# Four graph layers in one pass: residual by fp32 transposes, mask by two wide matmuls, neighbour projection first

## The edit

The first layer's residual is added from four fp32 transposes of `eb` into a bank of its own (use 7 of ring B), with a second VectorE addition, in place of eight identity matmuls inside the last feed-forward product (now use 8). The mask of the second layer's scores is written by one 512-column matmul a bank, ahead of both halves, in place of two of 256 columns. In the third layer the neighbour projection (`wm[..][:, 1]`) takes use 1 of ring D and the self projection use 2. The orders of all engines change.

```diff
 ORDER = {
-    "pe": "BABBDBCDADCBCCDACACBDADBCADAAADCCDBBAACAACBC",
-    "act": "DABCBABDCAACBCBADAADAABACDBADBDCDBDACACABBCAAACDAABCB",
-    "dve": "DCAADADBBDDBDBDAACCCCAACCBCBDDDAADAAAADADACBBBCBCCCBBDB",
-    "pool": "ABCBADCBABDAAABBC",
-    "sp": "XBBCDXD",
+    "pe": "BABBDBCADCDCBCDACABCBDADBDAACAABBAACAACDBCCDC",
+    "act": "BADCABDBCABCCAABDABABABDAADDBCDCAAAABBDAAACCACDCABCDB",
+    "dve": "DCAADADBBDDDBBDACACBCBACACCCADADBAADAAABABCBDBDCDCCBCBBD",
+    "pool": "ACBABDBCABADAABBC",
+    "sp": "BXCBDXD",
 }
...
-        RA, RB, RC, RD = ring("a", 0, 11), ring("b", 2, 8), ring("c", 4, 11), ring("d", 6, 10)
+        RA, RB, RC, RD = ring("a", 0, 11), ring("b", 2, 9), ring("c", 4, 11), ring("d", 6, 10)
...
 # vector, rest
                 RB.arrived(dve, g, 7)
+                dve.wait_ge(att_lo, g + 1)
                 RB.release(ve.tensor_tensor(y0, RB.bank(7)..., bc(b2_bc...), ALU.add), 7)
                 yield
                 RB.evacuated(dve, g, 7)
+                RB.arrived(dve, g, 8)
+                RB.release(ve.tensor_tensor(y0, RB.bank(8)..., y0, ALU.add), 8)
+                yield
+                RB.evacuated(dve, g, 8)
...
 # tensor, rest
+                for u in (4, 5):
+                    RB.evacuated(pe, g, u)
+                RB.acquire(pe, g, 7)
+                for t in range(T):
+                    for c in range(C):
+                        k = t * D + c * P
+                        last = te.transpose(RB.bank(7)[:, k:k + P], eb[:, c, t * P:t * P + P], ident32[:, :])
+                RB.filled(last, 7)
+                yield
                 pe.wait_ge(att_lo, g + 1)
                 RB.acquire(pe, g, 6)
...
-                RB.acquire(pe, g, 7)
+                RB.acquire(pe, g, 8)
                 for t in range(T):
-                    o = RB.bank(7)[:, t * D:t * D + D]
+                    o = RB.bank(8)[:, t * D:t * D + D]
                     cs = slice(t * P, t * P + P)
                     for c in range(C):
-                        if c == C - 1:
-                            for k in range(C):
-                                for s in range(2):
-                                    te.matmul(o[:, k * P:k * P + P], ott[s][:, k, cs], ident[:, :], start=False, stop=False)
                         last = mm3(o, [hdt[s][:, c, cs] for s in range(2)], [wf[s][:, 1, c, :] for s in range(2)],
                                    c == 0, c == C - 1)
...
 # tensor, dots
+                for b in range(2):
+                    te.matmul(RC.bank(4 + b).rearrange("p (m n) -> p m n", n=NODES), ident[:, :],
+                              bc(mask1..., [P, 2 * T * C, NODES]), start=True, stop=False)
                 for q in range(2):
                     if q == 1:
                         pe.wait_ge(s_half, 2 * g + 2)
-                    for b in range(2):
-                        te.matmul(RC.bank(4 + b)[:, q * G:q * G + G]..., ident[:, :],
-                                  bc(mask1..., [P, T * C, NODES]), start=True, stop=False)
...
 # tensor, last (vector, scalar and pool wait for the bank of the new numbers)
-                rows(RD, g, 1, xt2, [wm[s][:, 0] for s in range(2)], D)
+                rows(RD, g, 1, xt2, [wm[s][:, 1] for s in range(2)], D)
                 yield
-                rows(RD, g, 2, xt2, [wm[s][:, 1] for s in range(2)], D)
+                rows(RD, g, 2, xt2, [wm[s][:, 0] for s in range(2)], D)
                 yield
-                RD.evacuated(pe, g, 2)
+                RD.evacuated(pe, g, 1)
                 RD.acquire(pe, g, 3)
```

More of the change, by code:

```diff
@@ L559, in dots @@
                 if not first:
-                    RD.evacuated(pool, g - 1, 1)
+                    RD.evacuated(pool, g - 1, 2)
                 po.tensor_tensor(x2b, x2, bc(degb_bc[:, :].rearrange("p (a n) -> p a n", a=1), [P, T, D]),
@@ L752, in last @@
                 yield
-                RD.arrived(act, g, 2)
-                sc_.activation(mj[0][:, :, :], RD.bank(2).rearrange("p (t n) -> p t n", t=T), ACT.Copy).then_inc(mj_hi, 1)
+                RD.arrived(act, g, 1)
+                sc_.activation(mj[0][:, :, :], RD.bank(1).rearrange("p (t n) -> p t n", t=T), ACT.Copy).then_inc(mj_hi, 1)
                 yield
@@ L948, in rest @@
                 RB.evacuated(dve, g, 7)
+                RB.arrived(dve, g, 8)
+                RB.release(ve.tensor_tensor(y0, RB.bank(8).rearrange("p (t n) -> p t n", t=T), y0, ALU.add), 8)
+                yield
+                RB.evacuated(dve, g, 8)
                 yield from moments(ch, y0, st0, mv0, held0, var0_ready)
@@ L1015, in last @@
                 dve.wait_ge(mj_hi, g + 1)
-                RD.release(ve.tensor_tensor(mj[1][:, :, :], RD.bank(2).rearrange("p (t n) -> p t n", t=T),
-                                           mj[0][:, :, :].bitcast(F32), ALU.subtract), 2)
+                RD.release(ve.tensor_tensor(mj[1][:, :, :], RD.bank(1).rearrange("p (t n) -> p t n", t=T),
+                                           mj[0][:, :, :].bitcast(F32), ALU.subtract), 1)
                 yield
                 dve.wait_ge(x2b_ready, g + 1)
-                RD.arrived(dve, g, 1)
-                RD.release(ve.scalar_tensor_tensor(y2, RD.bank(1).rearrange("p (t n) -> p t n", t=T), deg[:, 0:1], x2b,
-                                                   ALU.mult, ALU.add), 1)
+                RD.arrived(dve, g, 2)
+                RD.release(ve.scalar_tensor_tensor(y2, RD.bank(2).rearrange("p (t n) -> p t n", t=T), deg[:, 0:1], x2b,
+                                                   ALU.mult, ALU.add), 2)
                 yield
-                RD.evacuated(dve, g, 1)
+                RD.evacuated(dve, g, 2)
                 RD.arrived(dve, g, 3)
@@ L1193, in rest @@
                 pe.wait_ge(hid_lo, g + 1)
-                RB.acquire(pe, g, 7)
+                RB.acquire(pe, g, 8)
                 for t in range(T):
-                    o = RB.bank(7)[:, t * D:t * D + D]
+                    o = RB.bank(8)[:, t * D:t * D + D]
                     cs = slice(t * P, t * P + P)
                     for c in range(C):
-                        if c == C - 1:
-                            for k in range(C):
-                                for s in range(2):
-                                    te.matmul(o[:, k * P:k * P + P], ott[s][:, k, cs], ident[:, :], start=False, stop=False)
                         last = mm3(o, [hdt[s][:, c, cs] for s in range(2)], [wf[s][:, 1, c, :] for s in range(2)],
                                    c == 0, c == C - 1)
-                RB.filled(last, 7)
+                RB.filled(last, 8)
             def cols(ring, g, u, src, ready):
@@ L1246, in dots @@
                     RC.acquire(pe, g, 4 + b)
+                for b in range(2):
+                    te.matmul(RC.bank(4 + b).rearrange("p (m n) -> p m n", n=NODES), ident[:, :],
+                              bc(mask1[:, :].rearrange("p (a n) -> p a n", a=1), [P, 2 * T * C, NODES]), start=True, stop=False)
                 for q in range(2):
@@ L1249, in dots @@
                         pe.wait_ge(s_half, 2 * g + 2)
-                    for b in range(2):
-                        te.matmul(RC.bank(4 + b)[:, q * G:q * G + G].rearrange("p (m n) -> p m n", n=NODES), ident[:, :],
-                                  bc(mask1[:, :].rearrange("p (a n) -> p a n", a=1), [P, T * C, NODES]), start=True, stop=False)
                     for t in range(T):
@@ L1262, in dots @@
                                     last = te.matmul(RC.bank(4 + b)[half, at_:at_ + NODES], q32[part, c, mine], k32[part, c, mine],
-                                                     start=False, stop=done)
+                                                     start=False, stop=done and q == 1)
                                     if done and s == 1 and q == 0:
```

## The computation

```python
# layer 0: 4-head graph attention, output attention, feed-forward
h   = elu(gat_heads(x, adj, W_heads, a_heads))
out = elu(gat_heads(h, adj, W_out, a_out))
y   = relu(out @ w1 + b1) @ w2 + b2 + out      # "+ out" is the residual of this change
L0  = layernorm(y) * gamma + beta
# layer 1: 8-head attention; scores = where(adj == 0, -inf, q k^T / sqrt(32))
L1  = softmax(scores) @ v @ Wo.T + bo
# layer 2: message passing
L2  = deg * (x @ Wi.T + b) + adj @ (x @ Wj.T)
# layer 3: single-head graph attention; output is [attention @ h, h]
```

## Baseline

| | before |
|---|---|
| median of 3 runs | 1546.06 us |
| the profiled execution's own time | 1546.16 us |
| its span in the profile | 1544.4 us |
| PE (matmul) busy | 1309.9 us, 85%, 14176 instructions |
| PE weight loads busy | 1185.5 us, 77% |
| VectorE (DVE) busy | 1033.8 us, 67% |
| ScalarE (ACT) busy | 889.7 us, 58% |
| GpSimd (POOL) busy | 630.1 us, 41% |
| PE busy from 700 to 1000 us | 276.5 of 300 us |
| granted TensorE clock, 200 to 1450 us | 1.00 |

### One profiled run, no edit

One profiled execution on the slowest core, in us unless ns is written; L12 is line 12 of the kernel. 1 busy time (PEld: TensorE's weight loads), 2 busy tenths in 40 slices (PEclk: granted clock), 3 DMA queues, 4 the chain that ended last, 5 costly groups with the idle time before them and its releaser, 6 DMA issues. The chain is left out here.

```text
span 1544.4 us, 40213 instructions
## 1 busy us (share of the span) xinstructions
PE 1309.9 (85%) x14176; PEld 1185.5 (77%) x14176; DVE 1033.8 (67%) x2588; ACT 889.7 (58%) x2794; POOL 630.1 (41%) x571
## 2 busy tenths in 40 slices
PE   0168999999999999999999999999999999999864
PEld 0057888888888888888888888888888888888763
DVE  4224677767776777776776777776777677777553
ACT  1234566666666666666666656666666666666421
POOL 2023444444445444444444544444344544444320
PEclk9998999999999999999999999999999999999875
DMA  4211110111111110111101111011111111010000
GB/s 114 81 31 32 36 42 21 42 42 42 36 34 42 39 42 25 36 42 42 42 27 42 39 42 36 25 42 42 42 34 36 42 39 42 19 42 24 24 13 16
DMA packets 68958, 59.33 MB, mean 38 GB/s; under 512 B 6625, under 2 KB 68513, under 8 KB 68801
## 3 DMA queue, kind: packets, MB, share of 16 engines
q1 hardware_dynamic: 68432, 58.22, 12.8%
q0 software_dynamic: 496, 0.73, 0.3%
HBM read 40.05 MB, written 8.39 MB: 31 GB/s over the span
## 5 line engine op out<-in xcount | busy, mean ns | idle before, releaser
L520 POOL TENSOR_TENSOR heads_lo<-work,heads_hi 128x512 fp32r<-128x512 f32 x128 | 164.3, 1294 | 122.7 <-ACT heads_hi L661 122.6
L667 ACT ACTIVATE work<-work,eps 128x2 f32<-128x2 f32 x160 | 47.3, 296 | 253.5 <-DVE work L842 253.5
L851 DVE TENSOR_SCALAR work<-work 128x256 f32<-128x256 f32 x320 | 144.2, 496 | 43.3 <-ACT work L669 40.7
L1068 PE MATMUL psum<-share,w_heads_hi 128*128 128x256 f32 x512 | 155.5, 304 | 15.3 <-DVE share L899 15.2
L906 DVE TENSOR_SCALAR work<-work 128x512 f32<-128x512 f32 x128 | 99.5, 777 | 80.5 <-ACT work L652 80.4
L1068 PE MATMUL psum<-w_out_hi,heads_hi 128*128 128x258 f32 x512 | 150.8, 294 | 0.1
L1070 PE MATMUL psum<-share,w_heads_lo 128*128 128x256 f32 x512 | 146.3, 286 | 0.0
L1069 PE MATMUL psum<-share,w_heads_hi 128*128 128x256 f32 x512 | 146.2, 285 | 0.0
L1069 PE MATMUL psum<-w_out_lo,heads_hi 128*128 128x258 f32 x512 | 144.7, 283 | 0.0
L1070 PE MATMUL psum<-w_out_hi,heads_lo 128*128 128x258 f32 x512 | 144.3, 282 | 0.0
L567 POOL TENSOR_TENSOR diag<-work,eye 128x128 f32<-128x128 f32 x32 | 12.8, 400 | 319.1 <-ACT work L765 319.1
(11 more groups left out here) (217 smaller groups left out, 4840.7 us busy)
## 6 DMA issues: line engine op xcount, KB each, us to landing
work<-x_dram SPq DMA_DIRECT2D x64, 256.0 KB, 2.9
work<-xT_dram SPq DMA_DIRECT2D x32, 256.0 KB, 3.2
x_swapped<-x_dram SPq DMA_DIRECT2D x64, 128.0 KB, 3.1
out_dram<-work SPq DMA_DIRECT2D x32, 256.0 KB, 2.2
wh_swapped<-wh SPq DMA_DIRECT2D x64, 64.0 KB, 2.6
v32x<-v SPq DMA_DIRECT2D x64, 64.0 KB, 2.1
h_swapped<-h SPq DMA_DIRECT2D x64, 32.0 KB, 1.9
work<-w_heads_dram SPq DMA_DIRECT2D x1, 1024.0 KB, 5.5
```

What stands on the lines that cost most here:

```text
L520: po.tensor_tensor(ht[1][:, C * h:C * h + C, :], hf[h % 2], ht[0][:, C * h:C * h + C, :].bitcast(F32), ALU.subtract).then_inc(ht_lo, 1)
L667: sc_.activation(rs[:, :, 0], mv[:, :, 1], ACT.Ln, bias=eps[:, 0:1]).then_inc(safe, 1)
L851: add[t](ve.tensor_scalar(dst[:, t, :], src[:, t, :], mv[:, t, 0:1], rs[:, t, 0:1], ALU.subtract, ALU.mult))
L1068: te.matmul(out, lhs[0], rhs[0], start=start, stop=False)
```

## Timing with the edit

The edit saved 3.4% of the run time.

| | before | after |
|---|---|---|
| median | 1545.27 us (4 runs) | 1492.26 us (4 runs, 1490.50 to 1493.27) |
| the profiled execution's own time | 1546.16 us | 1492.89 us |
| its span | 1544.4 us | 1490.2 us |
| adjacency product: mean of the 27 steps between its 28 starts in the loop | 43.19 us | 41.13 us |
| PE busy, share of the span | 1309.9 us, 85% | 1266.1 us, 85% |

The changed kernel takes 0.9655 of the time before (95% interval 0.9638 to 0.9672), 53.0 us less. The loop runs 28 times, so the adjacency product has 28 starts and 27 steps between them. They go from 195.8 to 1361.8 us before and from 198.0 to 1308.4 us after: 2.06 us less a step, 55.6 us in 27 steps. The spans differ by 54.2 us, since the first start is 2.2 us later and the stretch behind the last one 0.8 us shorter. All of the gain lies in the loop.

What follows compares the result with a forecast made beforehand. TensorE was taken to bound the kernel. Savings of 2.0 us a group, 64 us over 32 groups, less 0.7 us a group, 22 us, given back, led to 1504 us, range 1478 to 1532.

Steps and rivals of the forecast that it cites:

- TensorE bounds the loop: Whole loop: TensorE is busy nearly throughout, so a change counts by its effect on TensorE's stream and its short waits.
- The longest wait: Before the third layer's adjacency product: tied to L1022 only by bank order, it goes with neighbour projection first, 1.4 us a group.
- Five projections instead of four: TensorE's order: five projections, not four, stand between the first layer's logits and the adjacency product, helping remove its 1.4 us wait.
- The lighter residual and mask: TensorE work: transposes for identity passes save 0.3 to 0.4 us a group, two wide mask matmuls for four 0.2 us.
- The new order gives back 0.7 us a group: Attention output projection waiting for o_lo and new transposes needing eb: charged 0.7 us a group, 22 us.
- The way to the other side: Both ScalarE and VectorE chains show nearly fully on TensorE, 2.5 us a group: 80 us added, 1562 us; slower given 0.07.

## Looking back

### Why the prediction was right in size and wrong in its main reason

Forecast 1504 us (1478 to 1532), a gain of 42 us; measured 1492.26 us, a gain of 53. That the size is near is in part luck: waits that came back were put at 0.7 us a group and were 2.4, and terms left out on the other side, the five short waits among them, are larger still. It also counted 32 groups, where all of the gain lies in the loop, which runs 28 times.

Below, a step is the time from one adjacency product of the third layer to the next, one group's share of the loop.

**TensorE bounds the loop, so work and waits on it are what counts.** Right, with one thing left out. The loop's step fell from 43.19 to 41.13 us, 55.6 us in its 27 steps, the whole difference. But the time in which matmuls run is no fixed sum of the work: it is in part set by how closely they follow each other. It fell from 39.80 to 38.20 us a step, and 1.0 of these 1.6 us went with the matmuls unchanged and the clock at 1.00, by the new orders of the pieces (39.72 us with the exchange and the first fifteen pieces of TensorE's order, 38.69 with all new orders, the old work in both). The busy share does not show any of it: 85% before and after. The Trainium skill (Perfetto Trace Analysis, Identifying the Most-Contended Engine) says that matmul busy time is a poor measure of how near TensorE is to its limit and names the weight loads' share as one of two better ones. The trace agrees on the first; the second moved only from 77% to 78%.

**The longest wait, 1.4 us before the adjacency product, goes because the order of two PSUM banks alone ties the product to the VectorE pass over the self projection.** Here the prediction failed in its reason. The wait is gone in the changed kernel, but the exchange of the two projections does not take it away. With the exchange alone the kernel took 1570.4 us against 1544.1: the product no longer waited, and the transposition of the first layer's probabilities right behind it waited 1.38 us instead. At full clock that kernel's step was 43.16 us, no shorter than before; it was slower because the clock fell to 0.50 in 8 of its 27 steps, 2.5 us each. Both waits were kept by one chain: the second layer's k projection on TensorE, ScalarE's copy of k, the eight exponentials of the first layer's softmax behind it in ScalarE's order, VectorE's reciprocal (with the pass over the self projection behind it in VectorE's order), GpSimd's scaling. From the copy to the scaling's end it takes 4.84 us before and 4.83 us after. What takes the wait away is the self projection, 1.42 us of work outside the chain, placed behind the k projection. The exchange permits that placing. With the exchange and the first fifteen pieces of TensorE's order as in the changed kernel, and nothing else changed, both waits were gone and the kernel took 1517.0 us against 1543.8.

**Five projections instead of four between the first layer's logits and the product.** The count was right and its starting point wrong. With the logits one projection earlier and no exchange the old wait stayed at 1.4 us, and the kernel took 1556.9 us against 1544.1, since the logits themselves now waited 0.5 us for GpSimd's diagonal. The softmax starts with k's copy, not with the logits.

**The lighter residual and mask save 0.5 to 0.6 us a group.** Right in direction and somewhat low for this kernel: with the old work put back into the changed kernel it took 1513.8 us, 22 us more than the changed kernel by the ratios, and its step was 0.72 us longer. But added as it stands it would have been wrong elsewhere: the same two edits in the old order gave 1543.3 us against 1544.1, no gain clear of the noise, with waits for other engines 0.5 us a group longer, net. The shares of the residual and of the mask were not measured apart.

**The new order gives back 0.7 us a group.** This term was mis-sized. The wait of the attention output projection for the low part of its input (o_lo) was named and came, 1.3 us for 0.5. The wait of the new residual transposes for their input eb did not come: they fill time ahead of the fourth layer's logits, whose wait is 1.2 us without them and 0.8 us with them. Two others were not foreseen, 0.8 us for that layer's diagonal and 0.8 us for the DMA that swaps halves. So 2.4 us of waits came, not 0.7.

**Why the time is nevertheless lower than forecast.** Two terms were left out. The order also removes five waits of 0.2 to 0.4 us, 1.4 us a group together. And the long wait costs more than its listed idle time. The timeline of TensorE in the kernel before:

```profile
798.63 0.28 PE L1069 MATMUL psum<-w_proj_lo,xt 128*128 128x256 f32 x1
798.75 0.28 PE L1070 MATMUL psum<-w_proj_hi,xt 128*128 128x256 f32 x1
800.43 0.47 PE L1319 MATMUL psum<-mj_hi,adj_t 128*128 128x512 f32 x1 [1.40 <-DVE work L1022]
800.73 0.40 PE L1319 MATMUL psum<-mj_lo,adj_t 128*128 128x512 f32 x1
```

A running step takes 0.12 us from start to start; this one took 1.68, so 1.56 us were lost where 1.40 are listed, and the first product behind it took 0.30 us to its successor where the same pair after takes 0.23. That is 0.23 us beyond the idle time. Before there were seven waits a group, 3.3 us listed; after there are three, 2.9 us listed. If each cost 0.23 us more, an estimate from this one wait, they would be 4.9 and 3.6 us: 1.3 us less, and with 0.6 us of lighter work 1.9 us a group, where 2.06 was measured. That is not shown for waits in general. With the logits alone moved, an eighth wait of 0.53 us came, and the step grew by 0.53 us and not by 0.76; with the lighter work alone the same sum would have the step 0.3 us shorter, and it did not change (43.22 us). So how much of the closer packing of the matmuls is fewer restarts, and how much their new neighbours in the order, is open.

**The main cause of the measured outcome:** of the 53 us, 27 come from the exchange with the self projection put behind the k projection, which covers the 1.4 us wait for the first layer's softmax (and brings one of 0.5 us, so that the step falls by 0.90 us); 22 come from the lighter TensorE work, which was worth nothing in the old order; the other new orders add about 3 (1517.0 against 1513.8 us, within what those two measurements can tell). By the profiles these orders take 12 us off the loop and lose most of it while the pipeline fills and empties. Whether the new orders would do without the exchange was not measured.

**The way to the other side** was that the waits for o_lo and eb show nearly their full length, 2.5 us a group. It did not come: o_lo's rose to 1.3 us and eb's stayed away. But a slower outcome was near by another way: the exchange without the new order is 26 us slower than the kernel before.

### What to carry to other kernels

When an engine waits for a pass that is late, follow the late pass back through the in-order queues to the first instruction that itself waits for the bound engine; the wait is counted from there. Here it went when work outside that chain was put into that stretch; shortening the chain was not tried. Taking away the tie to a bank at its end only moved the wait to the next consumer. Saved work on the bound engine counts only where the waits after it do not grow. And the listed waits are not all that an order costs: the same matmuls at the same clock took 1.0 us a group less in another order.

### What the runs showed of the hardware

TensorE's clock can depend on where a wait stands, not only on its length. With the 1.4 us wait right ahead of the two 512-column matmuls the clock stayed at 1.00 in all 27 steps, in the kernel before and in the two variants that kept that place (the logits moved, the lighter work). With it right behind them, ahead of transposes, mask and 64-column matmuls, the clock fell to 0.50 for some 6 us in 8 of 27 steps (the exchange alone) and in 7 of 27 (the exchange with the logits moved), at 2.5 us a dip; the other steps stayed at 1.00. Why these groups and not the others is open. The Trainium skill (TensorE: Matmul & The Clock Gate, PE-mode transpose) says that a transpose does not count as busy for the clock in the same way as matmuls do. No run here shows it: transposes and other light matmuls always stand together, and the kernel before runs the same ones at 1.00. The changed kernel has a dip of this kind too, in one of its 27 steps. Its granted clock from 820 to 825 us was 0.66, behind a wait of 0.81 us at 819.29 and two runs of score matmuls:

```profile
820.00:825.00 5.00, 5.00 (x40) 4.51 (x37) 4.02 (x9) 2.50 (x6) 0.00 (x0) 0.66 0.00 0
```
